# Third attention of a fused two-layer kernel: the u and v projections as three products of fp16 halves

**Trace summary.** How to read it: one execution, slowest core, us unless ns; L and a number is a source line. 1 busy time by engine, 2 the same in 40 slices (tenths; PEclk the granted TensorE clock), 3 DMA queues, 4 the chain that set the end, 5 groups by cost and what they waited for, 6 DMA issues and landing times. The chain is left out here.

```text
span 998.5 us, 25544 instructions
## 1 busy us (share of the span) xinstructions
PE 924.7 (93%) x8820; PEld 717.9 (72%) x8820; DVE 665.4 (67%) x1556; ACT 510.2 (51%) x1013; POOL 563.7 (56%) x718
## 2 busy tenths in 40 slices
PE   4888888889999999999999999869999999999998
PEld 3655566577888666666566666459989988989997
DVE  5999999868777444344444455478999856565653
ACT  3888888733555222222322322245445457666674
POOL 6778888514777399999999930375566201001000
PEclk9999999999999999999999999979999999999999
DMA  6678888679998459766765656344444120211110
GB/s 181 147 177 173 191 202 182 140 232 365 318 343 309 153 164 227 190 199 172 176 123 116 140 110 128 86 124 137 147 138 142 59 94 24 63 45 42 44 53 32
DMA packets 219379, 152.02 MB, mean 152 GB/s; under 512 B 139040, under 2 KB 203904, under 8 KB 217472
## 3 DMA queue, kind: packets, MB, share of 16 engines
q1 hardware_dynamic: 209984, 115.80, 45.9%
q0 software_dynamic: 9280, 34.67, 10.3%
HBM read 70.72 MB, written 48.10 MB: 119 GB/s over the span
## 5 line engine op out<-in xcount | busy, mean ns | idle before, releaser
L177 PE MATMUL Ye<-wm,hT 128*128 x852 | 105.1, 273 | 0.2 <-DVE hT L1271 0.2
L177 PEld LDWEIGHTS Ye<-wm,hT 128*128 128x128 f16 x852 | 83.1, 98 | 24.8 <-issue 1.4
L177 PE MATMUL S<-wm,rows 128*128 x420 | 99.1, 379 | 0.2 <-issue 0.2
L2046 ACT ACTIVATE gf<-H,bup,wdesc 128x256 f32<-128x256 f32 x128 | 71.7, 564 | 53.7 <-DVE g L2019 33.4
L177 PE MATMUL ST<-wm,rows 128*128 x408 | 96.1, 379 | 0.6 <-issue 0.6
L2075 PE MATMUL H<-T6s,wm 128*128 128x256 f16 x768 | 94.0, 273 | 2.6 <-PEq L1483 1.6
L2087 PE MATMUL Y<-wm,g 128*128 128x256 f16 x768 | 93.8, 273 | 1.1 <-DVE g L2019 1.1
L2019 DVE SCALAR_TENSOR_TENSOR g<-gf,g 128x512 f16<-128x512 f32 x64 | 44.3, 693 | 72.0 <-ACT g L2051 72.0
L442 DVE TENSOR_REDUCE nmx<-S 128x8 bf16<-128x1024 f32 x64 | 78.0, 1219 | 12.1 <-PE S L611 11.9
L2075 PEld LDWEIGHTS H<-T6s,wm 128*128 128x128 f16 x768 | 75.0, 98 | 11.9 <-issue 1.9
L2087 PEld LDWEIGHTS Y<-wm,g 128*128 128x128 f16 x768 | 75.0, 98 | 10.2 <-DVE g L2019 1.7
(11 more groups left out here) (301 smaller groups left out, 2358.6 us busy)
## 6 DMA issues: line engine op xcount, KB each, us to landing
stage<-in_L_ffn_W_dram SPq DMA_DIRECT2D x24, 512.0 KB, 7.5
xs_d<-zeros SPq DMA_DIRECT2D x36, 256.0 KB, 3.5
ys_d<-ye SPq DMA_DIRECT2D x71, 128.0 KB, 2.0
bw<-in_L_ffn_up_weights_dram POOLq DMA_DIRECT2D x7, 1024.0 KB, 5.6
bw<-_L_ffn_down_weights_dram POOLq DMA_DIRECT2D x7, 1024.0 KB, 5.6
xb<-in_x_dram SPq DMA_DIRECT2D x16, 256.0 KB, 3.7
cb<-in_ctx_dram SPq DMA_DIRECT2D x16, 256.0 KB, 3.4
x_d<-x SPq DMA_DIRECT2D x32, 128.0 KB, 3.4
```

The source lines that it names most:

```text
L177: last = nc.tensor.matmul(bank, left[:, xp, c, :], wm[:, kind, bass.ds(e, 1), wp, c * width:(c + 1) * width], start=i == 0 and c == 0, sto ...
L2046: nc.scalar.activation(gf[:, q, j, :], H6[b % 4][:, :], ACT.Gelu, bias=bup[:, b:b + 1], scale=wdesc[:, 0:1]).then_inc(s_g6, 1)
```

**Old kernel.**

| | us |
|---|---|
| median of 3 runs (1000.95 to 1002.04) | 1001.84 |
| the profiled execution's own time | 1000.43 |
| its span in the profile | 998.5 |
| TensorE busy (matmuls) in the span | 924.7 |
| VectorE busy | 665.4 |
| GpSimd busy | 563.7 |
| ScalarE busy | 510.2 |

**Computes.**

```python
def _L1_xattn_ref(c, q, w_cq, b_cq, w_c, b_c, w_q, b_q, W_l, b_l):
    cq = jnp.einsum('bcd,bqd,d->bcq', c, q, w_cq) + b_cq
    s = (c @ w_c + b_c)[:, :, None] + (q @ w_q + b_q)[:, None, :] + cq
    a = jax.nn.softmax(s, axis=2)
    c2q_att = jnp.einsum('bcq,bqd->bcd', a, q)              # u
    b_att = jax.nn.softmax(jnp.max(s, axis=2), axis=1)
    q2c_att = jnp.einsum('bc,bcd->bd', b_att, c)[:, None, :]
    x = jnp.concatenate([c, c2q_att, c * c2q_att, c * q2c_att], axis=-1)   # c, u, v, c*q2c
    return x @ W_l.T + b_l
...
x = x + _L0_xattn_ref(_layernorm(x), ctx_1024, ctx_1024)
x = x + _L0_ffn_ref(_layernorm(x), ...)
x = x + _L1_xattn_ref(_layernorm(x), ctx_1024, ...)
x = x + _L1_ffn_ref(_layernorm(x), ...)
```

**Change tried.** The u and v projections become three fp16 products each (high by high, high by low, low by high). ScalarE writes the high half of u, scaled by 16, straight from PSUM, then the fp32 copy of u, scaled as well; GpSimd subtracts for the low half. v is multiplied by VectorE as before, ScalarE casts its high half, GpSimd subtracts its low half, after its two layer norm operations. The weights' halves are made once at the start of the stage (high by ScalarE, low by VectorE), and ScalarE scales the other two blocks of the weights in place; VectorE's last step takes the scale out. The normalisation of the attention weights moves from one VectorE multiplication to two on ScalarE.

```diff
+US = 16.0
-    nc.gpsimd.memset(sel3[32 * i:32 * i + 1, :], 1.0).then_inc(s_b5, 1)
+    nc.gpsimd.memset(sel3[32 * i:32 * i + 1, :], US * WS).then_inc(s_b5, 1)
...
+    wuv = wm[:, 2, 1, :, :]
+    us = lambda p: wm[:, 2, 2 + p % 2, :, 0:C * 2 * P]
+    vs = lambda p: wm[:, 2, 4 + p % 2, :, 0:C * 2 * P]
...
 # GpSimd, step i, after the indirect DMAs of pair i+3
+    pool.wait_ge(s_uT, i + 1)
+    if i >= 2:
+        pool.wait_ge(s_Z, i - 1)
+    nc.gpsimd.tensor_tensor(out=us(i)[:, LO, :], in0=flat(uT[:, i % 2, :, :, :]), in1=us(i)[:, HI, :],
+                            op=ALU.subtract).then_inc(s_ul, 1)
     (the two layer norm operations of pair i+2)
+    pool.wait_ge(s_vh, BASE_U + i + 1)
+    nc.gpsimd.tensor_tensor(out=vs(i)[:, LO, :], in0=flat(vT[:, i % 2, :, :, :]), in1=vs(i)[:, HI, :],
+                            op=ALU.subtract).then_inc(s_vl, 1)
...
 # VectorE
+    dve.wait_ge(s_wu, BASE_U + 3)
+    STT(wuv[:, LO, :], wl[:, C:3 * C, :].rearrange("p c d -> p (c d)"), WS, wuv[:, HI, :], ALU.mult,
+        ALU.subtract).then_inc(s_wu, 1)
...
     REC(pr5[:, p % 2, :], ps5[:, p % 2, :]).then_inc(s_pr, 1)
-    dve.wait_ge(s_pr, p + 1)
-    TT(pa[:, p % 2, :, :], pa[:, p % 2, :, :],
-       pr5[:, p % 2, :].unsqueeze(2).broadcast_to([P, 2, P]), ALU.mult).then_inc(s_pn, 1)
...
-    TT(x3[:, p % 2, :, :], Z5[p % 2][:, :, :], x2[:, p % 4, :, :], ALU.add).then_inc(s_x3, 1)
+    STT(x3[:, p % 2, :, :], Z5[p % 2][:, :, :], 1 / (US * WS), x2[:, p % 4, :, :], ALU.mult,
+        ALU.add).then_inc(s_x3, 1)
...
 # ScalarE, at its start of the stage
+    nc.scalar.mul(wuv[:, HI, :], wl[:, C:3 * C, :].rearrange("p c d -> p (c d)"), WS).then_inc(s_wu, 1)
+    for a, b, scale in ((0, C, US * WS), (3 * C, 4 * C, US * WS)):
+        nc.scalar.mul(wl[:, a:b, :], wl[:, a:b, :], scale).then_inc(s_wu, 1)
...
 # ScalarE, weights(p), attended(p), and after plain(i + 1)
+    act.wait_ge(s_pr, p + 1)
+    for j in range(2):
+        last = nc.scalar.mul(pa[:, p % 2, j, :], pa[:, p % 2, j, :], pr5[:, p % 2, j:j + 1])
+    last.then_inc(s_pn, 1)
...
-    nc.scalar.copy(uT[:, p % 2, :, :, :], U5[:, :, :, :]).then_inc(s_uT, 1)
+    act.wait_ge(s_ul, BASE_U + p - 1)
+    nc.scalar.mul(us(p)[:, HI, :], flat(U5[:, :, :, :]), US)
+    nc.scalar.mul(uT[:, p % 2, :, :, :], U5[:, :, :, :], US).then_inc(s_uT, 1)
...
+    def product_high(p):
+        if 0 <= p < NP:
+            act.wait_ge(s_vT, p + 1)
+            if p >= 2:
+                act.wait_ge(s_Z, p - 1)
+            nc.scalar.copy(vs(p)[:, HI, :], flat(vT[:, p % 2, :, :, :])).then_inc(s_vh, 1)
...
 # TensorE
+    def project_halves(p, rows, k, first):
+        for j in range(2):
+            for i, (xp, wp) in enumerate(PARTS):
+                for c in range(C):
+                    at = (c * 2 + j) * P
+                    nc.tensor.matmul(Z5[p % 2][:, j, :], rows[:, xp, at:at + P],
+                                     wuv[:, wp, (k + c) * D:(k + c + 1) * D],
+                                     start=first and j == 0 and i == 0 and c == 0, stop=False)
...
-    pe.wait_ge(s_uT, p + 1)
+    if p == 0:
+        pe.wait_ge(s_wu, BASE_U + 4)
+    pe.wait_ge(s_ul, BASE_U + p + 1)
...
-    project(p, uT[:, p % 2, :, :, :], lambda j, c: wl[:, C + c, :], True, False)
+    project_halves(p, us(p), 0, True)
...
-    pe.wait_ge(s_vT, p + 1)
-    project(p, vT[:, p % 2, :, :, :], lambda j, c: wl[:, 2 * C + c, :], False, False)
+    pe.wait_ge(s_vl, BASE_U + p + 1)
+    project_halves(p, vs(p), C, False)
```

More of the change, by code:

```diff
@@ L1481, in build_program @@
             SCALED_AT = 7
+            wuv = wm[:, 2, 1, :, :]
+            us = lambda p: wm[:, 2, 2 + p % 2, :, 0:C * 2 * P]
+            vs = lambda p: wm[:, 2, 4 + p % 2, :, 0:C * 2 * P]
+            s_wu, s_ul, s_vh, s_vl, BASE_U = s_qh, s_ql, s_eq, s_tq, NB
+            flat = lambda a: a.rearrange("p c j n -> p (c j n)")
             pair = lambda a, p: a[2 * p:2 * p + 2, :, :].rearrange("t p n -> p t n")
@@ L1519, in _ @@
                                             ap=slot[:, k, 2 * p + j:2 * p + j + 1], axis=0)).then_inc(s_yg[p % 2], 16)
+                        if 0 <= i < NP:
+                            pool.wait_ge(s_uT, i + 1)
[3 more added lines that the diff above has]
+                                                    op=ALU.subtract).then_inc(s_ul, 1)
                         p = i + 2
@@ L1769, in _ @@
                         plain(i + 1)
+                        product_high(i)
                         if i == NP - 1:
```

**Outcome.** Run time went up by 1.0%.

The changed kernel takes 1011.78 us, median of five (1010.23 to 1015.60), against 1000.95 us for the kernel before in the same comparison (999.82 to 1002.04): 1.0103 times the time, 95% interval 1.0082 to 1.0125. It is slower by about 10.8 us.

What follows compares the result with a forecast made beforehand. The prediction took TensorE to bound the third attention: waits of 0.95 us against 0.84 us saved a pair lose 1 to 2 us, plus about 2 at the start and 1 at the end; forecast 1005.5 us, range 998 to 1011.

Steps and rivals of the forecast that it cites:

- TensorE bounds the stage, and only its order counts: Third attention: TensorE has no idle time in steady pairs, so only whether each operand is ready in time matters.
- the 10.00 us that I read off: Steady part of the third attention: time for one pair of sequences, from one u projection to the next.
- The products save 0.84 us a pair: u and v projections: twelve fp16 products take 1.47 us against 1.89 us for four fp32, 0.42 us saved each.
- 0.7 us of wait for u: Before u's low-half products: low half there at about 726.0, TensorE free at 725.27, a wait in each pair.
- 0.25 us for v: Before v's low-half products: GpSimd's normalisation operations and subtraction take 2.65 us, TensorE comes after 2.4 us.
- the 0.95 that was forecast: Each steady pair: TensorE's waits for u and v together, in us, set against the 0.84 us saved.
- The 1.05 us that I took for a one-operand cast: GpSimd operation on 512 columns, used to estimate the subtraction; at that time, waits would be about 0.5 us.
- 1 to 2 us over the stage: All 16 pairs of the third attention: net loss from waits exceeding the product saving, about 0.1 us a pair.
- off the path: VectorE's multiplication removed in each step: claimed not to lie on the path that sets the time.
- the forecast's 0.11 us a step: Steady pairs: net loss, given as about 0.1 us a pair, from 0.95 us of waits against 0.84 us saved.
- 2 us at the start: Stage start: ScalarE's three weight scalings and VectorE's subtraction of 1024 columns delay the first pair by about this.
- 1 us at the end: Stage end: the last pair's longer chain adds this much.

Runs made afterwards that it cites:

- the second trace: The changed kernel run once more, unchanged, to get another timeline beside that of its slowest execution: 1011.55 us, one run.

**Why the prediction failed.**

**The main cause.** The fp16 halves need two GpSimd subtractions per pair, and these take back more than the products give. Without them, the same products brought the kernel to 993.7 us, 18 us under the changed kernel's 1011.6 to 1011.8 and 8 us under the kernel before. A steady step, the time from one pair of sequences to the next, was 9.59 us before, 8.75 us without the subtractions and 9.73 us with them. They cost in two ways. TensorE waits for the low half of u: with zeros written by GpSimd in its place, which left VectorE's operations in a steady step at their length, the step was 9.61 us and the kernel 1008.9 us. And GpSimd and VectorE hold each other up: with the subtractions running but TensorE not waiting for them, the step was 9.67 us and the kernel 1012.1 us. Both together make 9.73 us, far from the sum: the longer limit of the two sets the step. The two are not independent. The zeros took 1.56 us to write, about as long as the held-up subtraction (1.66 us); a free one takes 1.16 us, and with that the wait alone would, as an estimate, leave a step of about 9.2 us. So the hold-up is in both costs: it slows VectorE, and it makes the wait for u as long as it is. No run has the wait with a free subtraction.

**TensorE bounds the stage, and only its order counts: right before, wrong after.** Before, the steps were TensorE's own 9.59 us (the 10.00 us that I read off was the one longer step of the 13; no term of the sum used it). Once TensorE's work fell to 8.75 us, VectorE was a second limit close behind (busy 8.1 us of each step without the subtractions, 9.2 us with them and TensorE not waiting), and I did not ask what the change does to it.

**The products save 0.84 us a pair: right.** 9.59 to 8.75 us without the subtractions.

**0.7 us of wait for u and 0.25 us for v: the sum right by luck, both terms off.** The step came to 9.73 us, so 0.98 us are lost against 8.75, close to the 0.95 that was forecast. But all of it lies before u. I had put the subtraction at 1.2 to 1.35 us; it is 1.16 us when free and 1.66 us in the steady step, where it begins 0.04 us behind VectorE's product v. (The 1.05 us that I took for a one-operand cast is a multiplication by a tile of ones, which reads two tensors as the subtraction does.) v's low half is in time: the two layer norm operations ahead of its subtraction take about 1.0 us there, not 1.4.

**1 to 2 us over the stage, with VectorE's lost multiplication "off the path": this step failed.** The 13 steps from the third pair's scores cost 5.28 us. Ten ordinary steps took 1.78 us of that, somewhat more than the 1.1 us that the forecast's 0.11 us a step makes of them. Three steps took 3.50 us, and for them the sum had no term: they are those where the next block's first layer norms fall to VectorE and GpSimd. The kernel before absorbed two of them fully. After the change GpSimd, with two subtractions more, came late and TensorE waited 1.95 us in one; without the subtractions that step was an ordinary one of 8.75 us. In the other two TensorE waited 0.67 us for VectorE's centred rows. These two were long without the subtractions as well (9.90 and 9.49 us), so there VectorE's extra work has a part of its own once TensorE's step is shorter. VectorE lost a 0.44 us operation per pair and still grew: its mixing operations went from 478 to 641 ns and its products from 284 to 411 ns. With v alone as halves, where TensorE never waited for GpSimd, the hold-up by one subtraction was enough to keep the step at 9.61 us and the kernel at 1004.3 us.

**2 us at the start: a little high; 1 us at the end: a little low; the first pairs missing.** The first scores came 1.48 us later, and 1.49 us later when the start's work was added alone to the kernel before (1002.67 us, not told from the 1001.99 us of the kernel before beside it). The stage's end took 1.55 us more. The first two pairs took 1.25 us more, for which the sum had no term; TensorE waited 1.64 us there for GpSimd's first subtraction. Of the 9.6 us that the stage lost in the second trace (1.48, 1.25, 5.28 and 1.55), the prediction had 4 to 5.

**The direction was right, the size was not.** Slower was forecast with 0.62; 1005.5 us with a range to 1011 was too low for 1011.78. The forecast's own terms, 4 to 5 us on the 1001.84 us of before, make 1005.8 to 1006.8 us; the stated figure lies a little under them.

**The hold-up in the traces.** Beside a GpSimd subtraction a VectorE operation with two SBUF tensors took 1.29 us in place of 0.28, and beside GpSimd's writes of zeros the same group kept its 282 ns. The Trainium skill, "SBUF — State Buffer", section "Who interferes with whom", says: "A DVE instruction with two SBUF inputs contends with a GpSimd instruction that reads SBUF, not with one that only writes it". The traces agree on both halves. The subtraction that began behind the 0.69 us product v took 1.66 us against 1.16, and ended 1.01 us behind that product's end. The same section of the Trainium skill calls the hold-up an exclusive lock; were the subtraction blocked whole until the product's end, it would end 1.16 us behind it, so the trace is near that, 0.15 us short.

**What to carry to other kernels.**

When work moves from the engine that bounds to engines beside it, price two things for each new operation: its latency on the path, and what it does to the neighbours that run beside it. Here the subtraction for u was paid twice, by TensorE that waited for it and by the hold-up between GpSimd and VectorE, which also lengthened the subtraction itself, from 1.16 to 1.66 us. The subtraction for v, which nobody waited for, was paid by VectorE alone. Removing one of two such limits brought almost nothing (0.06 to 0.12 us of the 0.98 us a step, the wait kept at its full length), so a test that takes away one of them alone acquits the wrong suspect: take both away first, then put each back. And when one cost is put back by a stand-in, give it the length that the real operation would have without the other cost.

**What the runs showed of the hardware that was not expected.**

The size of the hold-up: a VectorE operation of 0.28 us took 1.29 us, and a normalisation pair with a single SBUF tensor each took 1.57 us in place of twice 0.41, beside subtractions of 1.15 and 1.66 us. GpSimd's writes of zeros (0.95 us for 1024 fp16 columns) did nothing of the kind to VectorE's operations with two SBUF tensors, but they did to the normalisations: with zeros written in place of the subtractions the same pair took 1.44 us beside the writes.

```profile
775.00 1.44 DVE L1710 TENSOR_SCALAR first<-first,mv,rs 128x256 f32<-128x256 f32 x2
775.02 0.95 POOL L1533 MEMSET wm<- 128x1024 f16 x1
```

So writes alone do not leave VectorE free in every step; that pair lies in one of the three long steps.

TensorE's clock at the stage's start differs from run to run of one kernel: in one trace of the changed kernel the granted clock was 0.50, the lower of its two levels, to about 672 us and again from 676 to 679, and the first to third scores took 21.83 us; in the other it was back at full speed at about 667 us and they took 18.41 us. Ahead of the second low stretch TensorE had idled 1.90 us for GpSimd's first subtraction; in the other trace it idled 1.64 us at the same place and the clock stayed high. What set it there stays open.
